# AdaLN block with causal attention on eight cores: the first warm-up matmuls become seven sets of four fp32 matmuls, one set member in each 32 rows of the array

## The chip, the cores and the metric

The kernel runs on the 8 cores of one Trainium2 chip, the same program on each. Two cores share one of the four batches: each takes every second query row, so each makes 512 of the 1024 output rows, and both work out keys and values for all 1024. The metric is the device time of the slowest core in microseconds (us); lower is better. Engines: PE is TensorE (matmuls), PEld its weight loads, DVE is VectorE, ACT ScalarE, POOL GpSimd, SP SyncE, which issues nearly all DMAs.

## The reference

```python
mod = (silu(c) @ wmod).reshape(4, 6, 1, 256)            # sa, ca, ga, sb, cb, gb
h = layernorm(x) * (1 + ca) + sa                         # x: 4 x 1024 x 256, fp32
q, k, v = h @ Wq.T + bq, h @ Wk.T + bk, h @ Wv.T + bv    # 16 heads of 16
attn = softmax(causal(q k^T) / sqrt(256))
x = x + ga * ((attn v) @ Wo.T + bo)
h = layernorm(x) * (1 + cb) + sb
x = x + gb * (h @ W_shared.T + w_top2sum * (h @ W_expert.T) + bias)
```

(`ga` and `gb` have their magnitude raised to at least 0.25; `w_top2sum` is the sum of the two normalized gate weights.) Warm-up matmuls compute nothing of this; what they write is overwritten or never read.

## The kernel before

The order of the work of every engine is written out by hand in one list, `ORDER`. Each engine walks this list and takes the steps that are its own; semaphores carry the dependences. The steps around the change, in order:

- `fill 0`: PE's first warm-up. It waits for `pool_const` 7, which GpSimd's last constant (`mask_b`, L475) raises, and then multiplies the 128x128 bf16 `ident_b` with the 128x256 bf16 `mask_b` 17 times (`FILL[0]`), into the bank `spare`, the last of the four banks of `ps_t`.
- `silu`: ScalarE and VectorE work out silu(c) for the modulation. VectorE does this right behind its five constants (`consts`, L867 to L872), each of which raises `dve_const`. GpSimd's `tails` waits for `dve_const` 5.
- `stats 0`, `rstd 0 0`, `norm 0 0`: layer norm of the first 512 rows on VectorE and GpSimd.
- `modc 0` (`modulation`, L962): eight fp32 matmuls with one moving column each, every one of them loading a 128x128 piece of `wm`. It waits for silu and for the DMA that brings the piece of `wmod`.
- `h 0 0`, `h 0 1` (L990): eight fp32 transposes of the normalized rows; ScalarE and VectorE apply the modulation and write `ht` (L613, L752).
- `fill 1` and `fill 2` (L1152): 5 and 1 further warm-up matmuls.
- `qk 0 0` to `qk 0 3` (L1001, L1003): keys and queries of the first half. The fp32 results are split into three bf16 parts (ACT L630, DVE L763, L766, L769), stored in DRAM by SP (L403) and read back in another layout (`stack`, L416).
- `score c t k` (L1033 with the mask matmuls L1039): maxima of the scores; these start when the first stacks have landed. Before them stand `gbc`, `v 0 0`, `v 0 1`, `modc 1`, `h 1 0` and `h 1 1`, among them also `stats 1` on VectorE.
- `attend u` (L1065, into `ps_t`), the exponentials on ScalarE (into `probs`), and `weigh u` (L1082): 48 units of attention. A `weigh` is four fp32 matmuls, one a head, with 128 rows and 17 columns of weights each; head h writes rows 32h to 32h+16 of one bank, `ps_o`.

An fp32 matmul call appears in the trace as two weight loads and two matmuls (the eight calls of `modc 0` as 16), a transpose as one of each. No matmul of this kernel uses only one 32-row part of the array's rows. The whole of the kernel is built around few PSUM banks: `ps_t` has four (two tiles `ps_t0`, `ps_t1` of two banks each), `ps_o` one, `ps_x` three.

Of the kernel before, what the change touches and what calls it, by code (L numbers as in the profile page):

```python
# [19 lines left out]
P = 128  # L20
# [4 lines left out]
H, DH = 16, 16  # L25
# [9 lines left out]
HG = 4  # L35
# [45 lines left out]
LAST_UNIT = {g: max(u for u, x in enumerate(UNITS) if NG * x[0] + x[1] == g) for g in range(GROUPS)}  # L81
NP_BUF = 4

FILL = (17, 5, 1, 3, 8, 1, 1, 12)

M_STEPS = 5

# [152 lines left out]
def adaln_block(nc, x, xo, c_t, wmod, wq_t, wk_t, wv_t, wo_t, wse_t, wgate, bqkv_t, rows, drop_key, out):  # L240
    with ExitStack() as ctx:
        def sb(name, shape, dt=F32):
            return ctx.enter_context(nc.sbuf_tensor(name, shape, dt))

        def pb(name, shape, dt=F32):
            return ctx.enter_context(nc.psum_tensor(name, shape, dt))

        def sem(name):
            return ctx.enter_context(nc.semaphore(name))
# [54 lines left out]
        probs = [sb(f"probs{i}", [P, HG, CQ]) for i in range(NP_BUF)]  # L304
# [22 lines left out]
        ps_t = [pb(f"ps_t{i}", [P, HG, CQ]) for i in range(2)]  # L327
# [21 lines left out]
        dve_const = sem("dve_const")  # L349
# [354 lines left out]
        def _(dve):  # L704
# [161 lines left out]
            def consts():  # L866
                dve.memset(mpart[:, :, :, :, :], MASKED).then_inc(dve_const, 1)  # L867

                dve.memset(score[:, :, E_GATE:], -1.0).then_inc(dve_const, 1)
                dve.memset(ps_o[:, 0:CQ], 0.0).then_inc(dve_const, 1)  # L870
                dve.memset(q_tail[:, :], 1.0).then_inc(dve_const, 1)
                dve.memset(k_tail[:, :], MASKED).then_inc(dve_const, 1)  # L872

            def silu_of_c():
                dve.wait_ge(silu_step, 1)
                dve.tensor_scalar(ect[:, :], ect[:, :], 1.0, None, ALU.add).then_inc(silu_step, 1)
                dve.wait_ge(silu_step, 2)
                dve.reciprocal(ect[:, :], ect[:, :]).then_inc(silu_step, 1)
                dve.wait_ge(silu_step, 3)
                dve.tensor_tensor(silu[:, :], ct[:, :], ect[:, :], ALU.mult).then_inc(silu_step, 1)  # L880

            consts()
            for what, *arg in PLAN:
                if what == "silu":
# [61 lines left out]
        def _(pe):  # L946
# [189 lines left out]
            def ffn(i, e):  # L1136
# [8 lines left out]
                                   start=(k == 0), stop=(k == KT - 1))  # L1145
                mm.then_inc(tile_mm, 1)

            def fill(n):


                for _ in range(FILL[n]):
                    pe.matmul(spare[:, 0:2 * P], ident_b[:, :], mask_b[:, :], start=True, stop=True)  # L1152

            pe.wait_ge(pool_const, 7)
            for what, *arg in PLAN:
                if what == "fill":
                    fill(*arg)
                elif what == "modc":
                    modulation(*arg)
# [81 lines left out]
```

## Time and profile before

| | |
|---|---|
| median of 2 runs | 154.7 us (154.29, 155.1) |
| the profiled execution, device time | 154.02 us |
| its span, slowest core (core 2) | 152.3 us |
| spans of the eight cores | 149.6 to 152.3 us |
| busy: PE, PEld, DVE, ACT, POOL | 91%, 56%, 61%, 45%, 35% |
| chain that ended last: PE, DMA, DVE | 78%, 11%, 5% |

A span runs from the first to the last instruction of a core; the device time of the profiled execution is 1.7 us above the largest span. The times in the rows below count from the start of a span. PEclk is the granted clock of TensorE as a share of 2.4 GHz; where the record has no entry yet, the view prints 1.00, so at the start of a core only the matmuls' own durations tell the clock.

### The profile page before, as it was taken

How to read it: one execution, taken by the hardware profiler on the slowest of the kernel's cores; microseconds unless marked ns; L12 is line 12 of the kernel's file. 1: busy time of each engine (PE TensorE's matmuls, PEld its weight loads, DVE VectorE, ACT ScalarE, POOL GpSimd, SP SyncE). 2: the span in 40 equal slices, each digit the busy share in tenths (PEclk: the TensorE clock that was granted, in tenths of full speed). 3: DMA queues.
4: the chain of work that ended last, by engine and by line, in shares of the span. 5: the costliest groups of instructions: out<-in, count | busy, mean ns of one | idle time of the engine just before them, and what ended most of it. 6: DMA issues, size and time to landing. Idle time of an engine off the chain costs nothing.

```text
span 152.3 us, 3009 instructions; the slowest of 8 cores (149.6 to 152.3 us)
## 1 busy us (share of the span) xinstructions
PE 138.4 (91%) x1136; PEld 85.1 (56%) x1136; DVE 92.6 (61%) x248; ACT 68.5 (45%) x110; POOL 53.8 (35%) x90
## 2 busy tenths in 40 slices
PE   3669999913999999999999999999999999999796
PEld 2469568901455656554546454544557458667594
DVE  6762087801304765798899697787659751533674
ACT  3002143130035365644537656665764797882130
POOL 7563103992004331736992210400220853030400
PEclk9999998865559999999999999999999999999999
DMA  2799985579994498993900000000000000011002
GB/s 71 215 254 338 92 88 131 168 178 228 356 260 116 100 254 227 214 307 65 265 24 6 0 0 4 0 0 4 0 0 4 2 0 4 0 37 36 0 0 69
DMA packets 15587, 15.68 MB, mean 103 GB/s; under 512 B 1522, under 2 KB 14066, under 8 KB 15574
## 3 DMA queue, kind: packets, MB, share of 16 engines
q1 hardware_dynamic: 15334, 14.96, 36.6%
q0 software_dynamic: 240, 0.54, 4.6%
q8 instruction: 9, 0.15, 0.5%
q14 instruction: 4, 0.03, 0.1%
HBM read 9.71 MB, written 5.24 MB: 98 GB/s over the span
## 4 chain that ended last, share of the span: by engine, by line
PE 78%; DMA 11%; DVE 5%; SPq 2%; issue 1%; POOL 1%; ACT 0%; POOLq 0%
PE ps_x L1033 14%; PE ps_o L1082 13%; PE ps_t L1065 12%; PE ps_x L1039 6%; PE ps_t L1001 6%; DMA ks<-k_parts 4%; DMA wm<-wmod 4%; PE ps_x L1144 4%; PE ps_x L962 2%; PE ps_x L1048 2%; DMA q_parts<-parts 2%; PE ps_t L1152 2%; PE ps_t L1015 2%; PE ps_t L1033 1%; PE ps_x L1003 1%
## 5 line engine op out<-in xcount | busy, mean ns | idle before, releaser
L775 DVE TENSOR_REDUCE mpart<-ps_x 128x1 f32<-128x512 f32 (+1 forms) x75 | 49.1, 687 | 28.3 <-PE ps_x L1039 23.2
L652 ACT ACTIVATE probs<-ps_t 128x1024 f32<-128x1024 f32 (+3 forms) x48 | 38.0, 809 | 17.7 <-PE ps_t L1065 17.3
L1033 PE MATMUL ps_x<-ks,qs 107*128 107x512 bf16 (+1 forms) x89 | 30.1, 356 | 6.2 <-DMA ks<-k_parts 5.8
L547 POOL TENSOR_SCALAR_AFFINE_SELECT probs<-probs 128x256 f32<-128x256 f32 x32 | 13.3, 415 | 46.8 <-ACT probs L652 46.5
L1082 PE MATMUL ps_o<-probs,v 128*17 128x256 f32 (+3 forms) x384 | 23.6, 330 | 0.1
L1065 PE MATMUL ps_t<-qs,ks 107*128 107x256 bf16 (+3 forms) x192 | 23.0, 247 | 0.0
L1065 PEld LDWEIGHTS ps_t<-qs,ks 107*128 107x128 bf16 x192 | 14.6, 98 | 7.2 <-issue 2.6
L1033 PEld LDWEIGHTS ps_x<-ks,qs 107*128 107x128 bf16 x89 | 8.4, 97 | 16.1 <-DMA ks<-k_parts 6.2
L1039 PE MATMUL ps_x<-mask_b,ident_b 128*64 128x128 bf16 x114 | 14.3, 248 | 0.0
L1039 PEld LDWEIGHTS ps_x<-mask_b,ident_b 128*64 128x64 bf16 x114 | 6.3, 107 | 12.1 <-issue 9.6
L1082 PEld LDWEIGHTS ps_o<-probs,v 128*17 128x17 f32 x384 | 8.0, 96 | 7.2 <-issue 4.6
L630 ACT ACTIVATE parts<-ps_t,bqkv 128x512 bf16<-128x512 f32 (+1 forms) x5 | 3.2, 644 | 19.2 <-PE ps_t L1001 19.0
L1152 PE MATMUL ps_t<-mask_b,ident_b 128*128 128x256 bf16 x48 | 8.4, 343 | 2.6 <-POOL mask_b L475 2.6
L1001 PE MATMUL ps_t<-ht,wk 128*128 128x512 f32 x16 | 10.7, 808 | 0.0
L657 ACT ACTIVATE qs<-ps_x 3x1024 bf16<-3x1024 bf16 x7 | 7.1, 1016 | 6.6 <-PE ps_x L1048 6.6
L484 POOL TENSOR_SCALAR ln_ve<-ln_mv_ 128x1 f32<-128x1 f32 (+1 forms) x6 | 1.7, 285 | 20.7 <-DVE ln_mv_ L720 20.6
L1152 PEld LDWEIGHTS ps_t<-mask_b,ident_b 128*128 128x128 bf16 x48 | 5.8, 122 | 4.4 <-POOL mask_b L475 2.6
L498 POOL TENSOR_TENSOR rest<-stage,parts 128x512 f32<-128x512 f32 (+1 forms) x4 | 3.6, 912 | 12.2 <-ACT stage L632 12.2
L1144 PE MATMUL ps_x<-wse_g,ht 128*128 128x256 f32 x24 | 6.4, 387 | 0.0
L613 ACT ACTIVATE ht<-ps_x,modc 128x512 f32<-128x512 f32 x2 | 1.5, 774 | 10.6 <-PE ps_x L990 10.6
L962 PE MATMUL ps_x<-silu,wm 128*128 128x1 f32 x16 | 3.5, 351 | 2.5 <-DMA wm<-wmod 2.5
L1001 PEld LDWEIGHTS ps_t<-ht,wk 128*128 128x128 f32 x16 | 3.9, 260 | 3.3 <-issue 2.8
(164 smaller groups left out, 197.2 us busy)
## 6 DMA issues: line engine op xcount, KB each, us to landing
ks<-k_parts SPq DMA_DIRECT2D x3, 768.0 KB, 7.5
k_parts<-parts SPq DMA_DIRECT2D x4, 384.0 KB, 6.7
qs<-q_parts SPq DMA_DIRECT2D x3, 384.0 KB, 8.2
xs<-x SPq DMA_DIRECT2D x4, 256.0 KB, 6.3
k_parts<-parts SPq DMA_DIRECT2D x4, 256.0 KB, 6.4
wm<-wmod SPq DMA_DIRECT2D x1, 768.0 KB, 10.9
q_parts<-parts SPq DMA_DIRECT2D x4, 192.0 KB, 7.1
ks<-k_parts SPq DMA_DIRECT2D x2, 384.0 KB, 6.4
```

The costliest lines, as they stand in the source:

```text
L547: pool.affine_select(out=pr, in_=pr, compare_op=ALU.is_ge, fill=0.0, base=1, pattern=[[0, HG], [2, OT]], channel_multiplier=-1).then_inc(m ...
L652: act.activation(probs[u % NP_BUF][:, :, 0:width], ps_t[u % 2][:, :, 0:width], ACT.Exp, scale=SCORE_SCALE).then_inc(exp_done, 1)
L657: act.activation(qs[M_ROW:M_ROW + MROWS, c, HG * t:HG * (t + 1), :].rearrange("p h n -> p (h n)"), bank_of(("m", c, t)).bitcast(BF16)[M_RO ...
L775: dve.tensor_reduce(mpart[:, t % 2, h0:h0 + heads, i - CI * c, piece], bank_of(("score", c, t, k))[:, 0:heads * keys].rearrange("p (h n) - ...
L962: mm = pe.matmul(bank[:, n:n + 1], wm[:, k, m, f * P:(f + 1) * P], silu[:, k:k + 1], start=(k == 0), stop=(k == KT - 1))
L1001: mm = pe.matmul(bank, wk[:, k, mt * P:(mt + 1) * P], keys, start=(k == 0), stop=(k == KT - 1))
L1033: mm = pe.matmul(o, qs[:, c, HG * t + h0 + h, q0:q0 + P], ks[:, HG * t + h0 + h, key0:key0 + keys], start=True, stop=not diagonal)
L1039: mm = pe.matmul(o[b * QB:(b + 1) * QB, beside], ident_b[:, b * QB:(b + 1) * QB], mask_b[:, SHARE * QB * b:SHARE * QB * (b + 1)], start=Fa ...
L1065: mm = pe.matmul(ps_t[u % 2][:, h, 0:width], ks[:, HG * t + h, j * P:(j + 1) * P], qs[:, c, HG * t + h, first:CQ], start=True, stop=True)
L1082: mm = pe.matmul(ps_o[32 * h:32 * h + DH + 1, first:CQ], v[:, j, HG * t + h, :], probs[u % NP_BUF][:, h, 0:width], start=(j == 0), stop=(u ...
L1144: mm = pe.matmul(bank[:, 0:D], ht2[:, k, i * P:(i + 1) * P], wse_g[:, k, e, :], start=(k == 0), stop=(k == KT - 1))
L1152: pe.matmul(spare[:, 0:2 * P], ident_b[:, :], mask_b[:, :], start=True, stop=True)
```

## The change

`fill 0` becomes another routine. VectorE writes one more constant: the first two of the four 256-column rows of `probs[0]` are set to zero (128 x 512, fp32), and this raises `dve_const` to 6. PE waits for it and then issues seven sets of four fp32 matmuls, all on these zeros. Member h of a set takes 17 rows (32h to 32h+16) for weights (17 x 128) and for the moving operand (17 x 512 in the first four sets, 17 x 256 in the last three), and writes all 128 rows of its own bank of `ps_t`. The rest of the program is as it was: `probs[0]` is written anew by the first exponential, and the banks by `qk` and later work.

```diff
-FILL = (17, 5, 1, 3, 8, 1, 1, 12)
+ROW_FILL = (512, 512, 512, 512, 256, 256, 256)
+FILL = (0, 5, 1, 3, 8, 1, 1, 12)
@@ VectorE, consts()
                 dve.memset(k_tail[:, :], MASKED).then_inc(dve_const, 1)
+                dve.memset(probs[0][:, 0:2, :], 0.0).then_inc(dve_const, 1)
@@ TensorE
+            def fill_in_row_groups():
+                pe.wait_ge(dve_const, 6)
+                zeros = probs[0][:, 0:2, :].rearrange("p h n -> p (h n)")
+                for wide in ROW_FILL:
+                    for h in range(HG):
+                        rows = slice(32 * h, 32 * h + DH + 1)
+                        pe.matmul(ps_t[h // 2][:, h % 2 * 2:h % 2 * 2 + 2, :].rearrange("p h n -> p (h n)")[:, 0:wide],
+                                  zeros[rows, 0:P], zeros[rows, 0:wide], start=True, stop=True)
+
             def fill(n):
+                if n == 0:
+                    fill_in_row_groups()
+                    return
                 for _ in range(FILL[n]):
                     pe.matmul(spare[:, 0:2 * P], ident_b[:, :], mask_b[:, :], start=True, stop=True)
```

## Rows read from the trace of the kernel before

**Rows 1.** The page's slices: granted clock in 40 equal slices.
```profile
PEclk9999998865559999999999999999999999999999
```
**Rows 2.** Spans and mean clocks of two cores.
```profile
core 2: 152.3 us, clock 0.948
core 7: 149.6 us, clock 0.924
```
**Rows 3.** Timeline of core 2, PE: start, us, instruction, count, idle before and its releaser.
```profile
2.62 3.81 PE L1152 MATMUL ps_t<-mask_b,ident_b 128*128 128x256 bf16 x17 [2.62 <-POOL mask_b L475]
8.96 3.54 PE L962 MATMUL ps_x<-silu,wm 128*128 128x1 f32 x16 [2.54 <-DMA wm<-wmod]
12.37 1.95 PE L990 MATMUL ps_x<-ident,xn 128*128 128x128 f32 x8
15.39 3.18 PE L1001 MATMUL ps_t<-ht,wk 128*128 128x512 f32 x4
18.41 1.06 PE L1003 MATMUL ps_t<-ht,wq 128*128 128x256 f32 x4
...
19.31 1.88 PE L1001 MATMUL ps_t<-ht,wk 128*128 128x512 f32 x4
...
27.67 2.18 PE L962 MATMUL ps_t<-silu,wm 128*128 128x1 f32 x16
36.00 0.37 PE L1033 MATMUL ps_x<-ks,qs 107*128 107x256 bf16 x1 [5.08 <-DMA ks<-k_parts]
```
**Rows 4.** Timeline of core 0, PE: the first fill.
```profile
2.62 3.47 PE L1152 MATMUL ps_t<-mask_b,ident_b 128*128 128x256 bf16 x17 [2.62 <-POOL mask_b L475]
```
**Rows 5.** Timeline of core 3: modulation (PE), first part of the keys (ACT).
```profile
8.66 2.31 PE L962 MATMUL ps_x<-silu,wm 128*128 128x1 f32 x16 [2.24 <-DMA wm<-wmod]
...
17.27 0.69 ACT L630 ACTIVATE parts<-ps_t,bqkv 128x512 bf16<-128x512 f32 x1 [4.44 <-PE ps_t L1001]
```
**Rows 6.** Timeline of core 4, PE: the first keys.
```profile
15.45 1.88 PE L1001 MATMUL ps_t<-ht,wk 128*128 128x512 f32 x4
```
**Rows 7.** Timeline of core 2: DVE's last constants, its start on silu.
```profile
1.02 0.27 DVE L870 MEMSET ps_o<- 128x256 f32 x1
...
2.04 0.91 DVE L872 MEMSET k_tail<- 128x1024 bf16 x1 [0.16 <-issue]
3.05 0.61 DVE L876 TENSOR_SCALAR ect<-ect 128x2 f32<-128x2 f32 x1
```
**Rows 8.** Timeline of core 2, ACT and DVE: first and last split of keys before the stacks.
```profile
18.61 0.69 ACT L630 ACTIVATE parts<-ps_t,bqkv 128x512 bf16<-128x512 f32 x1 [4.25 <-PE ps_t L1001]
19.33 0.75 DVE L763 SCALAR_TENSOR_TENSOR rest<-ps_t,bqkv,parts 128x512 f32<-128x512 f32 x1 [4.16 <-ACT parts L630]
...
25.22 0.66 DVE L769 TENSOR_TENSOR parts<-rest,parts 128x512 bf16<-128x512 f32 x1
```
**Rows 9.** Timeline of core 2, PE: one `weigh` at full width, and what follows it.
```profile
77.99 0.63 PE L1082 MATMUL ps_o<-probs,v 128*17 128x256 f32 x8
78.55 0.39 PE L1033 MATMUL ps_x<-ks,qs 107*128 107x512 bf16 x1
```
**Rows 10.** Windows of core 2: length, busy us per engine, PEclk, DMA share, GB/s.
```profile
25.00:28.00 3.00, 3.00 (x15) 2.56 (x14) 2.00 (x8) 0.71 (x2) 2.52 (x4) 0.81 0.68 198
32.00:42.00 10.00, 5.26 (x20) 2.23 (x21) 2.08 (x3) 0.00 (x0) 3.05 (x3) 0.50 1.04 282
46.00:50.00 4.00, 4.00 (x25) 2.08 (x24) 2.24 (x4) 1.95 (x4) 1.72 (x3) 1.00 0.40 119
```
**Rows 11.** The chain of waits, core 2: the two DMAs on it.
```profile
2.21 6.62 DMA wm<-wmod
...
30.57 6.77 DMA ks<-k_parts
```
**Rows 12.** L1065 in core 2 (all `attend`s): duration ns min/median/max, first and last start.
```profile
L1065 PE MATMUL ps_t<-qs,ks x192: 189/264/283, 58.0 to 135.7; 107*128 107x256 bf16 x96, 107*128 107x192 bf16 x32, 107*128 107x128 bf16 x32, 107*128 107x64 bf16 x32
```
**Rows 13.** The same in core 7.
```profile
L1065 PE MATMUL ps_t<-qs,ks x192: 189/264/283, 55.8 to 133.0; 107*128 107x256 bf16 x96, 107*128 107x192 bf16 x32, 107*128 107x128 bf16 x32, 107*128 107x64 bf16 x32
```

## The prediction, made before the changed kernel was run

> **What bounds the kernel now.** The chain of waits comes first: PE is 78% of it, and its early part is the DMA of `wm` [rows 11], the modulation, transposes, warm-up and keys on PE [rows 3], the splits on ACT and DVE [rows 8], and the DMA `ks<-k_parts` [rows 11]; PE idles 5.08 us for the latter before the first score at 36.00 [rows 3]. From there to the end PE leads. What happens before that score shifts all behind it; so the early path is where this change acts.
>
> The second view is the timeline of the start, core against core. `fill 0` takes 3.81 us in core 2, 0.22 us a matmul [rows 3]: 256 columns at 1.2 GHz, the lower level. In core 0 it takes 3.47 [rows 4], so the clock rose some 0.35 us of work before its end, about 3.0 us after its start. Then PE idles 2.5 us for `wm` [rows 3]. The same 16 modulation matmuls take 3.54 us in core 2, 2.31 in core 3 [rows 5] and 2.18 when they come again at 27.67 [rows 3]. The first keys take 3.18 us in core 2 (it gets the upper clock on the way, at about 18), 1.88 in core 4 [rows 6] and 1.88 for the second keys in core 2. So each core runs some of the path at half speed, and which part differs from core to core.
>
> The third view is the windows: after the stretch at 0.81 the clock falls to 0.50 while PE idles before the scores, and stays there over 32 to 42 us [rows 10]; the dip stands in the slices too [rows 1]. Last, the attention: first `attend` at 58.0 in core 2 and 55.8 in core 7 [rows 12, 13], with spans of 152.3 and 149.6 [rows 2]; the difference is 94.3 and 93.8. What is decided before 56 us is handed on to the end one for one.
>
> **Start of the new fill.** VectorE is done with its fifth constant at 2.95; the new one is 128x512 fp32, twice the 0.27 us of the 128x256 one [rows 7], so 0.54. PE starts at 3.6 instead of 2.62. Bounds: 3.5, and 4.1 if DVE is held by GpSimd as long as in the 0.61 us that a two-column operation took there [rows 7]. silu moves by the same 0.5 to 1.1 us from about 4.6; it is hidden by `wm`, which lands at 8.8 [rows 11]. Without that cover it would cost its 0.5. GpSimd's `tails` still waits for five, and nothing of the queues of SP and POOL moves.
>
> **Length of the new fill.** No row shows 32-row groups at work. The nearest is `weigh`: four fp32 calls in separate 32-column groups, 256 wide, eight matmuls; the next instruction starts 0.56 us later (77.99 to 78.55) [rows 9]. One call alone streams its columns in 0.43 us at the upper clock: the four matmuls, two calls, of the keys, 512 wide, take 1.88, of which 0.17 is the last one's tail, so 0.85 for a 512-wide call [rows 3]. A 256-wide set thus costs between 0.43 (full overlap, nothing beside) and 0.56; a 512-wide one between 0.85 and 0.99. Sum at the upper clock: 4 x 0.85 + 3 x 0.43 = 4.7 to 4 x 0.99 + 3 x 0.56 = 5.6; I take 5.2, and twice the streaming plus the same rest, 9.9, at the lower. With no overlap it is 16 x 0.85 + 12 x 0.43 = 18.8 us at the upper clock.
>
> The clock rises while it runs. It rose 3.0 us after the fill's start in core 0 and not within 3.8 in core 2; I take 4 us, for a range of 3.0 to 6.4. Then 4/9.9 = 40% is done at 7.6, the other 60% takes 3.1, and the fill ends at **10.7**. That is 1.7 us past the present start of the modulation (8.96), so the new fill no longer fits into the wait for `wm`: it is on the path.
>
> **What it gives back.** Modulation 2.2 for 3.54. Transposes: eight in 1.95, of which 1.74 are spacing, to 0.9. `fill 1` and `fill 2`, six matmuls, 1.28 to 0.64. First keys 3.2 (core 2, partly fast already) to 1.9. From the start of the modulation to ACT's first split core 2 took 18.61 - 8.96 = 9.65 us [rows 3, 8]; all at the upper clock it is 2.2 + 0.9 + 0.65 + 1.9 = 5.65. So the split starts at 10.7 + 5.65 = 16.35 at best. I add 0.4: the clock fell in core 3 behind a modulation that ran fast (it took 17.27 - 8.66 = 8.6 us for the same stretch, 3 more than at the upper clock) [rows 5], and may do so here in some cores; and the 0.81 level [rows 10] may come earlier, when PE works fast from 7.6 on. That makes **16.75**, against 18.61 in core 2 and 17.27 in core 3: 1.9 and 0.5 us earlier.
>
> **What is late next.** DVE is the follower: its splits run without a gap from 19.33 [rows 8] and then stores and stacks follow each other, so the shift passes on; part of it may be taken by the DMA (share 1.04 in 32 to 42) [rows 10]. The first score would come 1 us or so earlier, the return of the upper clock too, on average, though it comes in steps and can fall late in a core. The time is that of the slowest of eight cores: 1.9 us is the gain of a core that was late, 0.5 that of one that was not, and I take **1.0**. The sum for the profiled execution: 154.02 - 1.0 = 153.0. The median of the two runs is 0.7 above that execution, so the forecast for a median lies between 153.0 and 153.7: **153.4 us**.
>
> **Rivals.**
> 1. *The groups overlap only in part, or not at all: slower.* Two at a time makes 9.4 us at the upper clock: 2.0 are done at 7.6, the fill ends at 15.0, 4.3 later than forecast: 157.7. One at a time: 18.8, end at 24.4, 13.7 later: 167. It decides from the point where the fill is over 6.3 us long at the upper clock, 1.1 more than I take; there the gain of 1.0 is gone. For it: each call is two matmuls in the same rows, and all of a set have the full 128 columns. Against it: `weigh` has the same pairs and needs 0.56 us where one after the other would take 1.7 [rows 9].
> 2. *Weight loads set the pace.* In the modulation a load of 128 fp32 columns with its one-column matmul takes 2.18/16 = 0.136 us at the upper clock [rows 3]; 56 of them, if none overlaps another, are 7.6 us. Then 4 us (at the lower clock 3.54/16 = 0.22 each, 18 done) leave 38 x 0.136 = 5.2, and the fill ends at 12.8, 2.1 later: 155.5. `weigh` doesn't exclude this, as its loads have 17 columns. The Trainium skill, "TensorE: Matmul & The Clock Gate", Step-by-step, says that a load's time goes by its columns and not by its rows, so 17 rows with 128 columns would save nothing; that speaks for this case, and no row here has such a load.
> 3. *The fill doesn't raise the clock.* 17 rows of zeros could count for less than 128 rows of `ident_b`. Then it takes 9.9 us, ends at 13.5, and core 2's 9.65 us follow: 23.2, 4.6 later than before: 159. For it: nothing seen; against it: the attention, with its 17-column `weigh`s, holds 1.00 [rows 1].
> 4. *More than forecast.* Clock up after 3.0 us, 4.7 us of fill, no fall behind the modulation: end at 6.6 + 3.1 = 9.7, split at 15.4, 1.4 better than I take: 152.0, and in all cores at once with an early return of the clock 151.5.
> 5. *The early gain goes nowhere.* The DMA of the stacks, or a late return of the clock in one of eight cores, takes it back: 154.7. The slack is visible: cores that start the split within 0.1 us of each other (3 at 17.27, others near 17.4) end over 1 us apart.
>
> **How the numbers follow.** A measurement of this kernel can tell about 2% from no change: bounds of 151.6 and 157.8. Forecast (152.6 to 154.2): 0.43. Rival 5 (154.2 to 155.0): 0.18. Rival 2: 0.13. Rival 1: 0.12, half of it over 157.8 for sure and most of the rest near it. Rival 3: 0.05. Rival 4: 0.09, of which 0.07 past 151.6, with some luck of the median in it. Slower by over 2%: 0.14; faster by over 2%: 0.07; within: 0.79. For 8 in 10 the range goes from 151.9 to 156.2: it leaves out rivals 1 and 3 and the far end of 4.
>
> **What would show it.** In the changed profile: 56 matmuls of the new line between 3.6 and 10 to 11.5; starts in fours, some nanoseconds apart, and a set each 0.85 us at 512 columns after the clock's rise; the modulation without a wait for `wm`, in 2.2 us, right behind the fill; the first split at 16 to 17.5 in every core, where it was 17.3 to 18.6; attention to end still 94 us. It is wrong if the fill runs past 12, if the modulation takes over 3 us, or if the first split is early and the first `attend` is not.

## The result, and the profile after

The changed kernel takes 156.0 us (median of 35 runs, 154.4 to 159.9), the kernel before 155.4 us beside it (34 runs). The ratio is 1.0056, with a 95% interval of 1.0029 to 1.0083: slower by 0.4 to 1.3 us, inside the 2% that a single measurement can tell. This ratio, like those further on, leaves out the executions of either kernel that fell in a slower state, so it isn't 156.0/155.4. The forecast was 153.4 us, from a gain of 1.0, so it had the sign wrong; its range, up to 156.2, just holds the time.

The profiled execution took 156.06 us, with a slowest core (4) of 154.3 us, against 154.02 and 152.3 before [rows 2]. These two lie 2.0 us apart, more than the medians do, since each is the luck of one slowest core; the mean span of the eight cores went from 150.9 to 152.1 us.

The start on TensorE of that core, in the timeline (start us, us, engine, line, instruction, count, idle time before it and what ended it); the rows of before that answer to it are those of core 2 [rows 3]:

```profile
3.64 9.77 PE L1157 MATMUL ps_t<-probs 17*128 17x512 f32 x56 [3.64 <-DVE probs L874]
13.34 3.57 PE L964 MATMUL ps_x<-silu,wm 128*128 128x1 f32 x16
16.77 1.95 PE L992 MATMUL ps_x<-ident,xn 128*128 128x128 f32 x8
18.51 1.49 PE L1166 MATMUL ps_t<-mask_b,ident_b 128*128 128x256 bf16 x6
19.79 3.06 PE L1003 MATMUL ps_t<-ht,wk 128*128 128x512 f32 x4
22.68 1.06 PE L1005 MATMUL ps_t<-ht,wq 128*128 128x256 f32 x4
23.59 1.88 PE L1003 MATMUL ps_t<-ht,wk 128*128 128x512 f32 x4
...
34.57 0.70 PE L992 MATMUL ps_x<-ident,xn 128*128 128x128 f32 x4
36.05 0.37 PE L1035 MATMUL ps_x<-ks,qs 107*128 107x256 bf16 x1 [0.78 <-issue]
```

Three things are to be seen. The fill runs from 3.64 to 13.34, and the modulation behind it, without its old wait for `wm`, takes 3.57 us: half speed, as in core 2 of before. The first keys (19.79) need 3.06 us and the second (23.59) 1.88: only towards the end of the first, at 22.15 by the record of the granted clock, does TensorE come to its upper level. And from 3.64 on the engine hardly idles before the first score, which comes at 36.05, where core 2 of before had it at 36.00 with 5.08 us of idle time ahead of it [rows 3].

The fill's own group by duration (ns min/median/max, first and last start, forms):

```profile
L1157 PEld LDWEIGHTS ps_t<-probs x56: 282/328/333, 3.6 to 12.4; 17*128 17x128 f32 x56
L1157 PE MATMUL ps_t<-probs x56: 626/1052/1214, 3.6 to 12.8; 17*128 17x512 f32 x32, 17*128 17x256 f32 x24
```

The starts come in fours, 6 or 7 ns apart in this core. A 512-wide call is two of these matmuls and streams its columns in 0.85 us at the upper level (the keys, [rows 3]), so in 1.71 at the lower. Four such sets and three half as wide make 4 x 1.71 + 3 x 0.85 = 9.4 us, and 9.70 lie between 3.64 and 13.34: four groups run as one, at 1.2 GHz to the end. The fill's bounds are the same in all eight cores within 0.01 us. The Trainium skill, "TensorE: Matmul & The Clock Gate", Measured speedup vs the span model, gives 3.07 times for four row tiles. Here the 28 calls, one after the other, would stream for 16 x 1.71 + 12 x 0.85 = 37.6 us, an estimate from the same rows; they went through in 9.70, which is 3.9 times.

One caution on reading the clock. The record of the granted clock has no entry before its first change, and the views print 1.00 there. These are the page's slices of the changed kernel, which answer to [rows 1]:

```profile
PEclk9999999885559999999999999999999999999999
```

The second to fifth digit say 9, though TensorE ran at half speed from 3.6 us on, in this core until 22.15. The level in that stretch is read from how long the same matmuls take, not from this line.

ACT's first split in the latest and in the earliest core, the step in which keys leave TensorE; first core 4:

```profile
22.89 0.69 ACT L631 ACTIVATE parts<-ps_t,bqkv 128x512 bf16<-128x512 f32 x1 [4.12 <-PE ps_t L1003]
```

And core 3:

```profile
21.64 0.69 ACT L631 ACTIVATE parts<-ps_t,bqkv 128x512 bf16<-128x512 f32 x1 [2.86 <-PE ps_t L1003]
```

Before, they started at 17.27 in core 3 and 18.61 in core 2 [rows 5, 8]. So the split is some 4.5 us late in the mean, while the median time is up by 0.6. The table follows that shift, as means over the eight cores of one profiled execution each, in us:

| | modulation starts | first split | first score | clock back at the upper level | first attend | span |
|---|---|---|---|---|---|---|
| before | 9.0 | 17.8 | 34.8 | 43.9 | 56.8 | 150.9 |
| after | 13.3 | 22.3 | 35.3 | 44.8 | 57.9 | 152.1 |
| difference | 4.3 | 4.5 | 0.6 | 0.9 | 1.1 | 1.2 |

Of 4.5 us, 3.9 vanish between the first split and the first score. Two waits of before give way for it. TensorE's wait ahead of the score is one. The other is on SP, whose queue takes the second store of the keys. In core 3 of before (SP's timeline; the duration is the time that issuing held SP):

```profile
19.22 3.62 SPq L403 DMA_DIRECT2D k_parts<-parts  x1
```

In core 4 of the changed kernel the same store:

```profile
24.84 0.36 SPq L404 DMA_DIRECT2D k_parts<-parts  x1
```

SP was held until 22.8 in the one and is through at 25.2 in the other. What is under way in that time is in the DMA view of before, for 14 to 24 us in core 2 (queue: packets, MB, share of 16 engines; then issues with us to landing):

```profile
q0 software_dynamic: 208, 0.50, 65.4%
...
ks<-k_tail POOLq DMA_DIRECT2D x1, 352.0 KB, 7.5
...
qs<-q_tail POOLq DMA_DIRECT2D x2, 88.0 KB, 10.3
```

GpSimd's copies of the tails, issued at 13.9 to 16.0, take 65.4% of the time of the DMA engines for 0.50 MB, until some 24 us. A split that comes at 18 meets them; one at 22.5 hardly does. The landing of the stores shows where the 3.9 us go: SP issues the first store of the keys at 18.5 before and at 23.0 after, means over the cores, and the third one lands at 28.4 and 28.9.

### The profile page after: what moved, and what is told of

The parts are those of the page before. It is cut to its first block, busy times and chain, and to the rows that moved or that the text cites. A ratio compares the mean times of both kernels' runs of the same rounds, so it can differ in the third digit from the quotient of the medians.

```text
span 154.3 us, 3089 instructions; the slowest of 8 cores (149.9 to 154.3 us)
## 1 busy us (share of the span) xinstructions
PE 143.8 (93%) x1175; PEld 87.4 (57%) x1175; DVE 92.6 (60%) x249; ACT 68.5 (44%) x110; POOL 53.8 (35%) x90
## 4 chain that ended last, share of the span: by engine, by line
PE 85%; DMA 7%; issue 3%; DVE 2%; SPq 1%; POOL 1%; ACT 0%; POOLq 0%
PE ps_x L1035 14%; PE ps_o L1084 13%; PE ps_t L1067 12%; PE ps_t L1003 6%; PE ps_x L1041 6%; PE ps_t L1157 6%; DMA ks<-k_parts 4%; PE ps_x L1146 4%; DMA q_parts<-parts 2%; PE ps_x L964 2%; PE ps_x L1050 2%; PE ps_t L1166 2%; PE ps_t L1035 1%; PE ps_x L1005 1%; PE ps_x L1017 1%
## 5 line engine op out<-in xcount | busy, mean ns | idle before, releaser
L548 POOL TENSOR_SCALAR_AFFINE_SELECT probs<-probs 128x256 f32<-128x256 f32 x32 | 13.3, 415 | 47.4 <-ACT probs L653 47.1
L1084 PE MATMUL ps_o<-probs,v 128*17 128x256 f32 (+3 forms) x384 | 23.6, 330 | 0.1
L1067 PE MATMUL ps_t<-qs,ks 107*128 107x256 bf16 (+3 forms) x192 | 22.9, 247 | 0.0
L1157 PE MATMUL ps_t<-probs 17*128 17x512 f32 (+1 forms) x56 | 9.8, 881 | 3.6 <-DVE probs L874 3.6
L631 ACT ACTIVATE parts<-ps_t,bqkv 128x512 bf16<-128x512 f32 (+1 forms) x5 | 3.2, 644 | 16.6 <-PE ps_t L1003 16.4
L1003 PE MATMUL ps_t<-ht,wk 128*128 128x512 f32 x16 | 10.6, 798 | 0.0
L485 POOL TENSOR_SCALAR ln_ve<-ln_mv_ 128x1 f32<-128x1 f32 (+1 forms) x6 | 1.7, 284 | 25.3 <-DVE ln_mv_ L721 25.2
L1157 PEld LDWEIGHTS ps_t<-probs 17*128 17x128 f32 x56 | 5.1, 325 | 7.6 <-issue 3.8
L614 ACT ACTIVATE ht<-ps_x,modc 128x512 f32<-128x512 f32 x2 | 1.5, 774 | 15.2 <-PE ps_x L992 15.2
L490 POOL TENSOR_TENSOR ln_rs<-ln_ve,nhalf 128x2 f32<-128x2 f32 (+1 forms) x8 | 5.4, 675 | 0.5
```

The costliest lines, as they stand in the source:

```text
L490: pool.tensor_tensor(rstd[s][:, some], ve[s][:, some], nhalf[:, 0:min(n, XN)], ALU.pow).then_inc(ln_rstd[s][c], 1)
L548: pool.affine_select(out=pr, in_=pr, compare_op=ALU.is_ge, fill=0.0, base=1, pattern=[[0, HG], [2, OT]], channel_multiplier=-1).then_inc(m ...
L1003: mm = pe.matmul(bank, wk[:, k, mt * P:(mt + 1) * P], keys, start=(k == 0), stop=(k == KT - 1))
L1067: mm = pe.matmul(ps_t[u % 2][:, h, 0:width], ks[:, HG * t + h, j * P:(j + 1) * P], qs[:, c, HG * t + h, first:CQ], start=True, stop=True)
L1084: mm = pe.matmul(ps_o[32 * h:32 * h + DH + 1, first:CQ], v[:, j, HG * t + h, :], probs[u % NP_BUF][:, h, 0:width], start=(j == 0), stop=(u ...
L1157: pe.matmul(ps_t[h // 2][:, h % 2 * 2:h % 2 * 2 + 2, :].rearrange("p h n -> p (h n)")[:, 0:wide], zeros[rows, 0:P], zeros[rows, 0:wide], s ...
```

## Experiments

Two questions were open. Why did the clock not rise in a fill of 9.7 us: the zeros, the groups, or the 17 rows? And where did 3.9 of the 4.5 us go, and would an earlier split have been worth anything? Each of the kernels below was run with a profile; each table entry is a mean over the cores of it. In three of the four sets of runs, the kernel before and several others stood at a granted clock of 0.81 through the attention in some or all cores and took some 168 us; their traces up to the first score are like those elsewhere, and of them only that part is compared.

### What keeps the clock down

**ones**: the operands are ones, not zeros.

```diff
-dve.memset(probs[0][:, 0:2, :], 0.0)
+dve.memset(probs[0][:, 0:2, :], 1.0)
```

> The changed kernel with ones instead of zeros as the data of the row-group fill. Theory Z (zeros are what keeps TensorE's clock down): the clock rises during the fill in most cores, the 56 matmuls end before 12 instead of at 13.3, and the modulation's 16 matmuls take near 2.2 us somewhere. Theory R (17 rows in each group, or the groups themselves, are what keeps it down): as with zeros, fill 9.7 us long in all eight cores, modulation at 13.3 and 3.5 us long.

**full_rows**: one call a set over all 128 rows, in place of four calls.

```diff
-for wide in ROW_FILL:
-    for h in range(HG):
-        rows = slice(32 * h, 32 * h + DH + 1)
+for n, wide in enumerate(ROW_FILL):
+    for h in (n % HG,):
+        rows = slice(0, P)
```

> The changed kernel with each set of four 17-row matmuls replaced by one matmul with 128 rows, same widths, fp32, zeros, bank by bank: the same 9.4 us of streaming at the lower clock. Theory R: the clock rises during the fill, it ends between 9.5 and 11, the first split starts at 16 to 18.5 instead of 21.6 to 22.9. Theory Z: nothing changes, fill to 13.0. For the time: if the early path passes on one for one, 3 us less than the changed kernel; if the stores and stacks swallow it, under 1 us.

**rows32**: four calls a set as in the change, each with all 32 rows of its group.

```diff
-rows = slice(32 * h, 32 * h + DH + 1)
+rows = slice(32 * h, 32 * h + 32)
```

> The changed kernel with all 32 rows of each group used instead of 17, still four matmuls a set, still zeros. If the number of rows counts (theory R in its first form) the clock rises during the fill as it does with 128 rows in one matmul; if the split in groups counts, it stays down and the fill takes 9.7 us; theory Z also says it stays down.

TensorE's timeline of core 0 of each. The ones:

```profile
3.64 9.77 PE L1157 MATMUL ps_t<-probs 17*128 17x512 f32 x56 [3.64 <-DVE probs L874]
13.34 3.57 PE L964 MATMUL ps_x<-silu,wm 128*128 128x1 f32 x16
```

All rows in one call:

```profile
3.64 7.11 PE L1157 MATMUL ps_t<-probs 128*128 128x512 f32 x14 [3.64 <-DVE probs L874]
10.58 1.84 PE L964 MATMUL ps_x<-silu,wm 128*128 128x1 f32 x16
```

And 32 rows a group:

```profile
3.64 7.43 PE L1157 MATMUL ps_t<-probs 32*128 32x512 f32 x56 [3.64 <-DVE probs L874]
11.00 1.95 PE L964 MATMUL ps_x<-silu,wm 128*128 128x1 f32 x16
```

With ones, nothing changes, to the hundredth. With all rows used, in one call or in four, the same columns take 2.3 to 2.7 us less and the modulation behind them 1.8 to 1.95 us: the clock came up in the fill, at 6.6 to 9.1 us in `full_rows` and at 6.7 to 9.7 in `rows32`, in all eight cores of both. `rows32` differs from the change in nothing but 32 rows for 17, has the same 56 matmuls and the same starts in fours. So neither the zeros nor the grouping keeps the clock down; the number of rows does. (With 17 rows only zeros and ones were tried, not data that vary.)

**short** and **long** change only how long the fill of 17 rows is.

```diff
-ROW_FILL = (512, 512, 512, 512, 256, 256, 256)
+ROW_FILL = (512, 512, 256)                                # short
+ROW_FILL = (512,) * 8                                     # long
```

> The changed kernel with three sets (512, 512, 256) instead of seven: 4.3 us at the lower clock, from 3.64 to 8.0, so it ends before wm lands at 8.8 and the modulation starts when it did. 17 rows a group should not raise the clock in any core. The first split then starts at 18.4 to 19 in all cores. If the changed kernel's 0.9 us come from the four microseconds by which the fill overruns, they vanish: within 0.4 us of the kernel before. If they come from the clock that never rises, they stay.

> The changed kernel with eight sets of 512 columns: 13.7 us at the lower clock, the fill ends at 17.3, 3.9 later than in the changed kernel, and the first split starts near 26. Theory Q: the slack is used up at the changed kernel's 22 to 23, so the first score moves by 3 to 4 us, to 38 to 39.5, and the time by 3 to 4 us. If the slack were larger, the score would stay near 35.5. The clock again rises in no core during the fill.

The short one in core 5, and its wait for `wm`:

```profile
3.64 4.65 PE L1157 MATMUL ps_t<-probs 17*128 17x512 f32 x24 [3.64 <-DVE probs L874]
9.09 3.54 PE L964 MATMUL ps_x<-silu,wm 128*128 128x1 f32 x16 [0.81 <-DMA wm<-wmod]
```

The long one in core 0, with its first score:

```profile
3.64 14.04 PE L1157 MATMUL ps_t<-probs 17*128 17x512 f32 x64 [3.64 <-DVE probs L874]
...
38.58 1.06 PE L992 MATMUL ps_x<-ident,xn 128*128 128x128 f32 x4
39.43 0.42 PE L1035 MATMUL ps_x<-ks,qs 107*128 107x256 bf16 x1
```

The long fill ends at 17.61, 4.27 us behind the one of the change: just the two and a half further sets of 1.71 us, still at the lower level, after 14 us without a gap. In the two profiles of the changed kernel, in `ones`, `a_drop` (below) and `long`, 40 cores ran a fill of 17 rows for 9.7 us or more, and in none did the clock come up in it; nor in the eight of `short`, whose 4.65 us prove less. It came up in all 32 cores of `full_rows` and of three profiles with 32 rows a group, and in all 40 of five profiles with a long fill of bf16 matmuls.

### Where 3.9 us went, and what an earlier split is worth

**fill44**: the kernel before with a longer fill of its own kind, 44 matmuls of 128 rows.

```diff
-FILL = (17, 5, 1, 3, 8, 1, 1, 12)
+FILL = (44, 5, 1, 3, 8, 1, 1, 12)
```

> The kernel before with 44 instead of 17 bf16 fill matmuls: 9.4 us at the lower clock, from 2.62 on. All theories: the clock rises in all eight cores while it runs, so it ends near 8.5 to 10, against 13.3 for the row groups. The modulation then runs in 2.2 us from about 9 to 10 and the first split starts at 15 to 17. One-for-one passing on: 1 to 2 us faster than the kernel before. If the stores are held by something that ends at about 24 us whatever PE does: within 0.5 us of the kernel before.

**nofill**: none at all.

```diff
-FILL = (17, 5, 1, 3, 8, 1, 1, 12)
+FILL = (0, 5, 1, 3, 8, 1, 1, 12)
```

> The kernel before without its first 17 fill matmuls. The clock then rises in no core before about 15, and the first split starts at 18.5 to 19.5 in all cores instead of 17.2 to 18.6. If the stacks don't follow PE here (theory Q), the time stays within 0.3 us of the kernel before; if the early path passes on one for one, it is 0.5 to 1 us slower.

**rows32_t**, **fill44_t**: `rows32` and `fill44` unchanged, on another chip, for their times.

> The changed kernel with 32 instead of 17 rows in each group, timed. In one look the clock rose in all eight cores during the fill, and the first split came at 16.2 us on average, against 17.8 before and 22.3 with 17 rows; the first score moved only from 35.3 to 34.6. Theory Q (the copies of the tails hold SP's stores till about 23 to 24, so an earlier PE gains almost nothing): within 0.5 us of the kernel before, 0.5 to 1 us faster than the changed kernel. One-for-one passing on: 1.5 us faster than the kernel before.

> The kernel before with 44 bf16 fill matmuls instead of 17, timed. First split at 15.2 on average in one look, first score at 34.2, against 17.8 and 34.8 before. Theory Q: 0 to 0.6 us faster than before. One-for-one: 2.6 us faster.

The clock came up at 5.3 to 8.4 us in `fill44` and `fill44_t`. Ordered by the first split, the profiles give:

| | first split | first score | between |
|---|---|---|---|
| fill44 | 15.2 | 34.2 | 19.0 |
| fill44_t | 15.3 | 34.6 | 19.4 |
| full_rows | 16.1 | 34.4 | 18.3 |
| rows32 | 16.2 | 34.6 | 18.4 |
| rows32_t | 16.2 | 34.5 | 18.3 |
| before | 17.8 | 34.8 | 17.0 |
| short | 18.3 | 34.7 | 16.5 |
| nofill | 18.5 | 34.5 | 16.0 |
| ones | 22.2 | 35.4 | 13.2 |
| after | 22.3 | 35.3 | 13.1 |
| long | 26.3 | 39.5 | 13.1 |

From 15.2 to 22.3 us, 7 us of the split move the score by some 1 us. From 22.3 to 26.3 the score moves by 4.1, one for one. The 13.1 us are TensorE's own work between the two (keys, queries, `gbc`, `v`, `modc 1`, `h 1`): in `long` it idles 0.07 us ahead of the score, in the mean, and 0.58 in the changed kernel, against 4.54 before. All above 13.1 is waiting for the stacks, and the change used it up almost to the last. It stands just before the bend: another microsecond of fill would have cost a microsecond.

The same thing says why the kernels with an early clock gain so little. `fill44` has the split 2.6 us earlier than before and the score 0.6. `nofill` has it 0.7 later and the score 0.3 earlier: the 17 matmuls of before bring nothing as far as the score. In these kernels, before included, and in `short`, the last of the first three stores of the keys lands at 28.0 to 28.5 us in the mean, wherever the split stands. TensorE waits in its place, here in core 1 of `fill44`:

```profile
9.96 1.84 PE L962 MATMUL ps_x<-silu,wm 128*128 128x1 f32 x16
...
35.02 0.37 PE L1033 MATMUL ps_x<-ks,qs 107*128 107x256 bf16 x1 [8.39 <-DMA qs<-q_parts]
```

The times: `rows32_t` had a median of 155.49 us and `fill44_t` of 155.13 (6 runs each), `full_rows` 156.26 and `fill44` 153.72 (4 runs each), `rows32` 156.19 in its one run. These are beside a kernel before that was held at 0.81, and settle nothing finer than that; the last set below does. What `nofill`, `short` and `long` were expected to show in the time stays unmeasured for the same reason.

**b_drop** and **a_drop** ask for the tails: the load that GpSimd waits for ahead of its copies is issued second on SP, in the kernel before and in the changed one.

```diff
+sp.dma_start(drop[M_ROW:ALL_ROWS, :], drop_key).then_inc(drop_loaded, 16)   # behind the first load
 ...
-sp.dma_start(drop[M_ROW:ALL_ROWS, :], drop_key).then_inc(drop_loaded, 16)   # behind the other loads
```

> The kernel before with the DMA drop<-drop_key issued second on SP instead of ninth, so that GpSimd's copies of the tails (about 0.5 MB in small packets, issued at 13.9 to 16.0) start at about 11. Theory Q (while these copies move, SP's second store of the keys can't be queued, it is accepted only at 22.8 to 24.2, so the stacks don't follow PE): SP's second store is accepted 2 to 3 us earlier, the first score comes up to 2 us earlier, time 1 to 2 us less. Rival P (the stacks are held by the DMA engines' total load or by DVE): no change over 0.5 us.

> The changed kernel with the same early drop DMA. Theory Q: its stores are not held at all (0.36 us each at 24.8), since its first split comes at 21.6 to 22.9, so nothing is gained, and it is now 1 to 2 us behind the kernel before with the early drop. Rival P: it stays 0.5 to 1 us behind it, as without the edit.

The copies were issued only 2.1 us earlier in the mean (at 12.52 in core 0 of `b_drop`), since GpSimd reaches them no sooner. In `b_drop` SP was still held in the second store, until 21.9 to 23.3, and the first score came at 34.98 (34.75 before). In `a_drop` the store was not held to begin with, and the score came at 35.31 (35.34). That is too small a move to tell anything of the tails.

**tails_late** holds the copies back until the third part of the first queries is ready; **fill44** otherwise.

```diff
+pool.wait_ge(part_ready[0][2], 2)
 pool.dma_start(ks[M_ROW:ALL_ROWS, :, :], ...)
```

> The 44-matmul kernel in which GpSimd waits, before it issues the copies of the tails, for the third part of the first queries (about 19 us), so that the copies stand behind SP's first stores and not ahead of them. Theory Q: SP's second store of the keys, which was queued at 17.2 and accepted only at 22.4, is accepted at once (0.4 us at about 17); the first stacks land 3 us or more earlier. The score also needs the tails, whose landing moves from about 25 to near 30, so the first score could start at 30 to 32. Rival P (the load of the DMA engines as a whole holds the stacks): the stacks land no more than 1 us earlier.

SP in core 1 of `fill44`, three stores in one line:

```profile
16.05 8.76 SPq L403 DMA_DIRECT2D k_parts<-parts  x3
```

And in core 1 of `tails_late`:

```profile
16.14 2.31 SPq L403 DMA_DIRECT2D k_parts<-parts  x3
...
23.08 6.10 SPq L416 DMA_DIRECT2D qs<-q_parts  x1
```

The first copy went out at 19.2 to 20.2 us, and the stores were taken without a stop. So SP's hold moves with the tails' copies. But then it is 6.10 us long on the first stack of the queries, which was to bring the data back. The stack of the keys just ahead of it, issued at 22.07 without a hold, landed only at 32.67, 10.6 us later; in core 3 of before it took 5.4 (27.76 to 33.16). The first score came at 33.6, 0.6 us earlier than in `fill44`, for a hold that had moved by some 6. So the hold is where the DMA's load shows, not what it costs, and the first stacks landed 0.6 to 0.8 us earlier in the mean, as rival P of the expectation had it.

### The last set

The changed kernel again (**after_u**), `fill44` and `rows32` again (**fill44_u**, **rows32_u**), and **tails_early**: `fill44` with the load of `drop` second on SP, and GpSimd's copies ahead of its first statistics.

```diff
-fill 0, silu, tails, stats 0, norm 0 0, rstd 0 0, store 0 0 0, copy_tails, spread, modc 0,
+fill 0, silu, tails, copy_tails, stats 0, norm 0 0, rstd 0 0, store 0 0 0, spread, modc 0,
```

> The changed kernel itself once more, as the reference for the three beside it: fill 9.7 us with the clock down in all cores, first split 21.6 to 22.9, and 0.5 to 1 us slower than the kernel before.

> The 44-matmul kernel timed again. From the traces (first score 34.2 against 34.8, and the return of the clock that moves with it) theory Q gives 0.3 to 0.8 us less than the kernel before; one-for-one passing on would be 2.6 us less.

> 32 rows a group, timed again: between the kernel before and 0.5 us less; 0.6 to 1.2 us less than the changed kernel, which differs from it only by the 15 rows.

> The 44-matmul kernel with the tails brought forward: drop<-drop_key is issued second on SP and GpSimd makes and copies the tails ahead of rstd 0 0, so the copies are issued at about 7 to 9 instead of 13.4 to 15. Theory Q: they are done by 17 to 19, SP's second store (17.2) is held 1 to 2 us at most instead of 5.2, and the stacks land 2 to 4 us earlier, near 31; the first score then starts as soon as PE is through with h 1 1, at about 29 to 32; time 1.5 to 3 us less than the kernel before. The price: wm lands later, up to 2 us, beside the copies, and rstd 0 0 up to 1.7 us later, both mostly under the fill. Rival P (total DMA load): the stacks land at 34 as before, and the time is no better than with 44 matmuls alone.

| | ratio to before, 95% | median, executions | first split | first score | first attend |
|---|---|---|---|---|---|
| after_u | 1.0036 (0.9977 to 1.0095) | 155.11, 10 | 22.5 | 35.4 | 57.3 |
| rows32_u | 0.9962 (0.991 to 1.0014) | 155.44, 10 | 16.3 | 34.5 | 56.2 |
| fill44_u | 0.9925 (0.9879 to 0.9971) | 156.07, 12 | 15.3 | 34.0 | 56.2 |
| tails_early | 0.9910 (0.9856 to 0.9965) | 154.64, 12 | 16.4 | 34.9 | 54.4 |

By the ratios, the kernel with 17 rows is slower than before, if at all different, and with the 44 bf16 matmuls it is faster by 0.3 to 1.2%. `rows32_u` lies between, and its interval holds 1. `fill44` and `tails_early` beat both kernels; they are not told apart from each other. The medians of all executions do not repeat this order: the kernel before has 155.72 (35 executions), and `fill44_u` 156.07. In 7 of its 12 executions one core ended over 3 us behind the median core, as in 16 of 35 of before, and that is more than any gain measured here.

`tails_early` answers the question of the tails from the other side. The copies went out at 7.7 to 9.8 us, and SP's three stores were taken in 2.31 us in core 5. But the tails now compete with the loads, and TensorE has to wait 5.37 us for the second `wm`, in core 5, where it landed at 24.71 us (in core 3 of before at 17.25):

```profile
17.56 1.02 PE L1001 MATMUL ps_t<-ht,wk 128*128 128x512 f32 x2
...
24.85 3.75 PE L973 MATMUL ps_x<-wm,silu_b 128*128 128x256 f32 x8 [5.37 <-DMA wm<-wmod]
...
34.34 0.60 PE L990 MATMUL ps_x<-ident,xn 128*128 128x128 f32 x4
34.78 0.27 PE L1033 MATMUL ps_x<-ks,qs 107*128 107x256 bf16 x1
```

The first stack went out at 27.39, 5.3 us later than in core 1 of `tails_late`, as its stores had landed late. It is not what the score waited for, though: the stack of the queries landed at 34.23, and TensorE went from its transposes into the score without idle time, in all eight cores. What sets the score here is TensorE's own work behind the late `wm`, and it comes no earlier than before. Early or late, the 0.5 MB of the tails take their share ahead of it. What this order does gain is of another kind: its clock is back at the upper level at 28.1 to 31.7 us, where before it came back at 42.6 to 45.3, so that the first scores run at full speed (0.27 us here for 0.37) and the first `attend` comes 2.4 us earlier than before. In four of the eight cores it fell again at about 35, until 42. TensorE had run without idle time from 24.85 on there (core 5, clock back at 29.0), where before it idled ahead of the score. The early return was not foreseen, and no run isolates it.

## Why the prediction was wrong, and where it was right

**Start of the fill: right.** 3.64 us, as worked out, and nothing went wrong for `silu`, GpSimd or the queues.

**Length of the fill, the overlap: right.** Four groups as one, without any of the rest taken over from `weigh` [rows 9]: 9.7 us at the lower level for a forecast of 9.9. Rivals 1 and 2 (part overlap, weight loads as the pace) did not come about; the loads lay beside the matmuls.

**"The clock rises while it runs. ... I take 4 us": this is the step that failed.** It rose in none of eight cores, and the fill ended at 13.3, not 10.7; the modulation took 3.57, not 2.2; the first split came at 22.3, not 16.75. The 4 us came from matmuls with 128 rows [rows 3, 4], for which they are good (before, the clock came up 2.9 to 4.0 us after the fill's start in five of eight cores), and were carried over to matmuls with 17. Rival 3 named this very thing (the rows, and the zeros, which `rows32` clears), and its split at 23.2 is close to the latest core's 22.9. It had 0.05, because the attention, with its 17-column `weigh`s, holds the upper level [rows 1]. That row was the wrong one: there a `weigh` uses all 128 rows for 17 columns, and the matmuls of the scores stand beside it. `rows32` shows that the rows alone decide it: 32 for 17 in each group, all else alike.

**"What is decided before 56 us is handed on": right from `attend` on, wrong ahead of the first score.** From the first `attend` to the end it is still 94 us in the mean (152.1 - 57.9 = 94.2). But "the shift passes on" along splits, stores and stacks did not hold: of +4.5 us, +0.6 arrived; of -2.6 in `fill44`, -0.6. This is why rival 3, right in its mechanism, was wrong in its price: 159 for 156. The idle 5.08 us ahead of the first score [rows 3] and the DMA share of 1.04 [rows 10] were both there to be read as a cushion, and the prediction took them for part of the path.

**What it gives back: mis-sized either way.** 1.9 us for a late core rested on both steps. In the kernels in which the clock did rise, and the split came at 15.2 to 16.3, even before the 16.75 forecast here, the score came 0.1 to 0.8 earlier. That is rival 5, that the early gain goes nowhere, as far as the first score. The forecast's fill with its clock is `rows32`: it gives 0.9962, 0.6 us, and not surely that; its interval, 0.991 to 1.0014, holds the forecast's gain of 1.0 us as well as none. Of the 2.6 us between 153.4 and 156.0, 1.0 is this gain, 0.6 the loss in its place, and 1.0 the base: the forecast stands on 154.4 for the kernel before, and the median of 34 is 155.4.

**What would show it.** Three signs had been named for a miss, and two of them came about: a fill past 12 us and a modulation over 3. The third, an early split without an early `attend`, came about in `rows32` (split 1.6 us earlier, `attend` 0.2) and in part in `fill44` (2.6 and 0.8).

**What stays open.** How many rows between 17 and 32 it takes was not tried, nor whether it is the rows in a group or those of the whole array (68 for 128), nor 17 rows with data that vary. Which of the transfers between the first split and the first score sets the 34 to 35 us is not settled: later tails moved the hold and hardly the score, and earlier ones put the wait for `wm` in its place. And 0.9 us later comes the clock's return in the changed kernel (44.8 for 43.9), which makes the 0.6 us of the score into 1.1 at the first `attend`; that it follows from the later score is likely and was not tested.

## To carry to other kernels

A warm-up has to be made of matmuls like those that were seen to bring the clock up; fewer rows of the array are another kind of work, though the engine is busy to the last nanosecond. Whether it worked is read from the duration of the next well-known matmul, not from the granted clock, which has no entry before its first change. And before a shift is handed down a chain, look for the idle time at the end of it: ahead of the first score there were 4 us to swallow a loss, and they would have swallowed most of a gain as well.

## What the runs showed of the hardware

- Four fp32 matmuls in four groups of 32 rows, each with its own bank, run wholly at once: 9.70 us for what one after the other would stream in 37.6 (estimated above), with weights of 128 columns each. With 17 or with 32 rows makes no difference in this.
- Matmuls with 17 rows in each of four groups, without a gap for 9.7 and for 14.0 us, left TensorE at 1.2 GHz in 40 cores of 40; with 32 rows a group it was at 2.4 GHz by 9.7 us in 24 of 24. Zeros and ones are alike in it.
- SP was held for 2.6 to 4.8 us (before) and 5.1 to 6.6 (`fill44`) in issuing one store of the keys, while GpSimd's copies of the tails were under way; in `long`, after them, issuing the second of them takes 0.36 us in all eight cores. It does not go by the copies being under way alone: in core 5 of `tails_early` the second store was taken in 0.36 us at 17.96, and the copies landed only at 19.9 to 23.6. The copies are not of small packets, as some of the expectations say: nearly all their bytes go in packets of 4096 bytes.
- In three sets of runs cores stood at 0.81 from 41 to 51 us on to the end, two to all eight of them, also two of the four of a die beside two at 1.00 (cores 2 and 3 of `b_drop`), and their spans were 164 to 172 us. Times of 166 us and more came in 23 of 25 executions of the kernel before in these sets, and in 1 of 21 of `full_rows`, `rows32`, `fill44`, `rows32_t` and `fill44_t` beside them; but `tails_late`, with as early a clock, had them in 5 of 6. Its cause is open.
- Single cores fell to the lower level for 6.8 us at about 60 us, one core in each of eight of the 18 profiles. This is such a core, core 6 of `full_rows`, by windows (stretch, length, busy us of PE, PEld, DVE, ACT, POOL with counts, PEclk, DMA share, GB/s):

```profile
44.00:59.00 15.00, 13.44 (x74) 7.85 (x72) 7.68 (x20) 7.76 (x14) 5.19 (x6) 1.00 0.92 231
59.00:66.00 7.00, 7.00 (x51) 3.47 (x54) 4.40 (x8) 1.79 (x3) 2.88 (x5) 0.57 0.82 186
66.00:80.00 14.00, 14.00 (x146) 6.98 (x137) 11.28 (x24) 7.79 (x12) 8.45 (x14) 0.97 0.59 159
```

It is busy throughout, gets half the clock for seven microseconds, and ends at 154.8 us, where the other seven end at 149.3 to 152.3.
